# Rounding steps of two units interleaved in the fill, x loaded ahead of the constants, and a later wait in layer 4, in a fused five-convolution kernel

**Profile.** One profiled execution on the slowest core, in us unless ns is written; L12 is line 12 of the kernel. 1 busy time (PEld: TensorE's weight loads), 2 busy tenths in 40 slices (PEclk: granted clock), 3 DMA queues, 4 the chain that ended last, 5 costly groups with the idle time before them and its releaser, 6 DMA issues.

```text
span 456.3 us, 17287 instructions; the slowest of 8 cores (450.8 to 456.3 us)
## 1 busy us (share of the span) xinstructions
PE 429.7 (94%) x7848; PEld 173.5 (38%) x7848; DVE 283.8 (62%) x502; ACT 302.3 (66%) x478; POOL 73.2 (16%) x144
## 2 busy tenths in 40 slices
PE   0798999989999999999999999999999999999994
PEld 0242343333433443443433433443333443443351
DVE  4899899786674838476674848476666314151424
ACT  6897968895967769494957768494948161625420
POOL 0001250212300041112200150102222040112010
PEclk9989999989999999999999999999999999999999
DMA  7833311008061441608061432504030302021306
GB/s 201 233 109 96 96 49 49 1 1 188 4 150 39 57 132 44 146 3 186 4 150 40 72 117 43 146 3 117 4 95 1 94 2 82 15 54 44 84 14 184
DMA packets 15480, 35.92 MB, mean 79 GB/s; under 512 B 2224, under 2 KB 2992, under 8 KB 15408
## 3 DMA queue, kind: packets, MB, share of 16 engines
q1 hardware_dynamic: 15408, 34.83, 30.2%
HBM read 18.05 MB, written 16.78 MB: 76 GB/s over the span
## 4 chain that ended last, share of the span: by engine, by line
PE 86%; DVE 3%; ACT 3%; DMA 3%; issue 2%; POOL 1%; SPq 1%; DVEq 0%; POOLq 0%; ACTq 0%
PE psum L341 51%; PE psum L382 32%; PE psum L314 3%; DMA x_in<-in_x 2%; DMA out<-o 1%; POOL t L876 1%; DVE o L784 1%; ACT t L562 1%; ACT mag L500 1%; ACT low L508 0%; ACT dist L528 0%; DVE mag L704 0%; DVE mag L710 0%; ACT t L546 0%; DVE big L699 0%
## 5 line engine op out<-in xcount | busy, mean ns | idle before, releaser
L341 PE MATMUL psum<-t,w 64*64 64x512 f32 (+2 forms) x2112 | 232.3, 585 | 2.0 <-issue 2.0
L382 PE MATMUL psum<-t,w 32*32 32x512 f32 (+3 forms) x4224 | 150.0, 580 | 3.2 <-ACT t L546 1.7
L341 PEld LDWEIGHTS psum<-t,w 64*64 64x64 f32 x2112 | 78.7, 133 | 148.4 <-issue 144.6
L562 ACT ACTIVATE t<-psum,b 128x1024 f32<-128x1024 f32 (+33 forms) x48 | 51.5, 1103 | 118.0 <-PE psum L382 60.0
L382 PEld LDWEIGHTS psum<-t,w 32*32 32x32 f32 x4224 | 70.8, 103 | 73.2 <-issue 53.9
L582 ACT ACTIVATE hid<-logs,ml,norm 128x64 f32<-128x64 f32 (+31 forms) x256 | 89.3, 455 | 5.8 <-PE psum L341 5.8
L876 POOL TENSOR_SCALAR t<-t,cst 128x16 f32<-128x16 f32 (+3 forms) x96 | 35.2, 391 | 317.1 <-ACT t L562 240.9
L784 DVE SCALAR_TENSOR_TENSOR o<-psum,b_out,t 128x256 f32<-128x256 f32 (+31 forms) x126 | 51.5, 481 | 36.9 <-PE psum L341 20.1
L747 DVE TENSOR_SCALAR t<-psum,b 128x1024 f32<-128x1024 f32 (+16 forms) x25 | 23.1, 945 | 61.1 <-PE psum L341 33.5
L763 DVE SCALAR_TENSOR_TENSOR t<-psum,b,t 128x512 f32<-128x512 f32 x64 | 43.5, 743 | 18.3 <-PE psum L382 14.6
L685 DVE TENSOR_SCALAR mag<-mag 128x1032 bf16<-128x1032 bf16 (+2 forms) x34 | 18.8, 554 | 36.2 <-ACT mag L500 36.0
(11 more groups left out here) (49 smaller groups left out, 181.0 us busy)
## 6 DMA issues: line engine op xcount, KB each, us to landing
out<-o SPq DMA_DIRECT2D x64, 256.0 KB, 5.7
x_in<-in_x SPq DMA_DIRECT2D x31, 516.0 KB, 7.1
w<-in_w SPq DMA_DIRECT2D x4, 192.0 KB, 7.5
x_in<-in_x SPq DMA_DIRECT2D x2, 258.0 KB, 3.7
raw<-in_w SPq DMA_DIRECT2D x1, 192.0 KB, 2.7
cst<-in_const SPq DMA_DIRECT2D x1, 130.5 KB, 4.8
scl<-in_scalars SPq DMA_DIRECT2D x1, 1.5 KB, 4.7
ml<-in_mlp SPq DMA_DIRECT2D x1, 1.5 KB, 5.4
```

The lines of the kernel that those rows point to most:

```text
L341: mm = pe.matmul(put[HALF * z:HALF * (z + 1), 2 * band + p, lo:lo + n], big_w[lanes, band, dx], cols(src, lanes, 2 * band + z), start=begi ...
L382: mm = pe.matmul(put[at:at + QUAD, 2 * band + p, lo:lo + n], small_w[lanes, band, dx], cols(src, lanes, 2 * band + z), start=begin and dx ...
L562: a = act.activation(t[l][:, slots, PITCH + at:PITCH + at + m], banks(l, i)[:, slots, skip + off:skip + off + m], ACT.Relu, bias=b[:, l:l ...
```

**Starting point.**

| what | value |
|---|---|
| time, median of 3 runs | 456.39 us (455.25 to 456.79) |
| the profiled execution's own time | 458.3 us |
| span of its slowest core (core 4) | 456.3 us |
| spans of the 8 cores | 450.8 to 456.3 us |
| TensorE matmuls busy | 429.7 us (94%) |
| ScalarE busy | 302.3 us (66%) |
| VectorE busy | 283.8 us (62%) |
| GpSimd busy | 73.2 us (16%) |
| HBM over the span | 76 GB/s |

**Task.**

```python
def reference(x, ...):                                   # x: (32, 16, 256, 256) f32
    # layer 0: x and W rounded to posit(8, 1), 3x3 convolution, 16 to 16 channels, bias
    x = conv2d_same(positize(x, 8, 1), positize(W, 8, 1)) + b[None, :, None, None]
    # layers 1 and 2: residual blocks of two 3x3 convolutions
    for w1, b1, w2, b2 in blocks:
        x = conv2d_same(relu(conv2d_same(x, w1, b1)), w2, b2) + x
    # layer 3: a bias from relative positions
    rel = jnp.tril(idx[:, None] - idx[None, :]).astype(jnp.float32)
    pos = jnp.maximum(rel.max(axis=-1), jnp.abs(L_multiplier * init_L))[:, None]
    nd = jnp.log(jnp.abs(c * rel) + 1.0) / (jnp.log(jnp.abs(c * pos) + 1.0) + 1e-06)
    h = jax.nn.relu(nd[..., None] * W1[0] + b1)
    bias = jnp.einsum('qkm,mh->qkh', h, W2) + b2
    return x + bias.transpose(2, 0, 1)[None]

def posit_round(x, n, es):                               # n = 8, es = 1
    ax = jnp.clip(jnp.abs(x), 2.0 ** -12, 2.0 ** 12)
    e_tot = jnp.floor(jnp.log2(ax))
    k = jnp.floor(e_tot / 2)
    fbits = jnp.maximum(n - 1.0 - jnp.where(k >= 0, k + 2.0, -k + 1.0) - es, 0.0)
    frac = jnp.round((ax / 2 ** e_tot - 1.0) * 2 ** fbits) / 2 ** fbits
    return jnp.sign(x) * jnp.clip((1.0 + frac) * 2 ** e_tot, 2.0 ** -12, 2.0 ** 12)
```

**Change tried.** In the fill VectorE's eight steps of a unit become functions of their own, and those of neighbouring units alternate: while one unit ends (add, subtract, place), the next has its steps between. ScalarE's calls are ordered to match. VectorE takes over half of the first eviction of layer 0. The column `b_out`, which needs small matmuls of `flat`, is made after ScalarE's part of that eviction and no longer before it. Five small loads become one (`b`, `ml`, `scl` and `wm` are now slices of `cst`), which is issued behind the first four loads of x; the weights of layers 1 to 4 each get a semaphore, are waited for by their own layer, and are issued among the loads of x. The warming matmuls are 4 rounds ahead of the small matmuls and 2 ahead of layer 1, for 5, 3 and 2. Layer 4 waits for `hid` ahead of its bias matmuls, no longer ahead of its first pass.

```diff
@@ -45,7 +45,7 @@
 RING_I, BASE_I, TWICE_I = 12, 4, 4
 FILLING = 4
 SHARED = 1
-WARM = (5, 3, 2)
+WARM = (4, 2)
 RING_S = 8
 RING_Q = 12
 FLAT_I, FLAT_S = RING_I * PITCH, RING_S * PITCH
...
@@ -252,20 +253,17 @@
             sp.dma_start(raw[:], w0).then_inc(w0_landed, 16)
             load(0)
             load(1)
-            sp.dma_start(cst[:], consts).then_inc(consts_landed, 16)
-            sp.dma_start(scl[:], scalars).then_inc(consts_landed, 16)
-            sp.dma_start(ml[:], mlp[:, 0:3]).then_inc(consts_landed, 16)
-            sp.dma_start(b[:], biases).then_inc(consts_landed, 16)
-            sp.dma_start(wm[:], mlp[:, 3:]).then_inc(mlp_landed, 16)
             load(2)
             load(3)
-            sp.dma_start(w[1][:], ws[0]).then_inc(weights_landed, 16)
+            sp.dma_start(cst[:], consts).then_inc(consts_landed, 16)
+            sp.dma_start(w[1][:], ws[0]).then_inc(weights_landed[1], 16)
             load(4)
-            for l in range(2, NCONV):
-                sp.dma_start(w[l][:], ws[l - 1]).then_inc(weights_landed, 16)
             load(5)
+            sp.dma_start(w[2][:], ws[1]).then_inc(weights_landed[2], 16)
             load(6)
+            sp.dma_start(w[3][:], ws[2]).then_inc(weights_landed[3], 16)
             load(7)
+            sp.dma_start(w[4][:], ws[3]).then_inc(weights_landed[4], 16)
 
             for s in range(LAST + 2):
 
@@ -301,6 +299,7 @@
 
 
                 put = psum[:, TURN[4, c] % 2].rearrange("p g (r w) -> p g r w", w=WB)
+                pe.wait_ge(hid_ready, c + 1)
                 for band in range(BANDS):
                     m = lower_blocks(c, band)
                     for p in range(2):
@@ -450,8 +449,10 @@
                     to_aligned(0, i, q_rows, RING_Q)
                 elif l in (1, 3):
                     if l == 1 and i == 0:
-                        pe.wait_ge(weights_landed, 16 * (NCONV - 1))
+                        pe.wait_ge(weights_landed[1], 16)
                         pe.wait_ge(b_out_step, 2)
+                    if l == 3 and i == 0:
+                        pe.wait_ge(weights_landed[3], 16)
                     c = min(i, CHUNKS - 1)
                     pe.wait_ge(read_out[l - 1], c + 1)
                     if l == 1 and i == 0:
@@ -460,31 +461,31 @@
                         pe.wait_ge(doubled[l - 1], (c + 1) // 3)
                     to_shifted(l, i)
                 elif l == 2:
+                    if i == 0:
+                        pe.wait_ge(weights_landed[2], 16)
                     pe.wait_ge(masked[1], i + 2)
                     to_aligned(2, i, t_rows[1], RING_S)
                 else:
-                    pe.wait_ge(hid_ready, i + 1)
+                    if i == 0:
+                        pe.wait_ge(weights_landed[4], 16)
                     pe.wait_ge(masked[3], i + 2)
                     to_aligned(4, i, t_rows[3], RING_S)
 
 
             pe.wait_ge(w0_landed, 16)
-            pe.wait_ge(q_ready, 2)
+            pe.wait_ge(q_ready, 3)
             keep_warm(0, WARM[0])
             pe.wait_ge(flat_ready, 1)
-            pe.wait_ge(mlp_landed, 16)
             for quad in range(SLOTS):
                 mm = pe.matmul(psum[QUAD * quad:QUAD * (quad + 1), 1, 0, 0:1], wm[0:HALF, :], flat[0:HALF, :],
                                start=True, stop=True, skip_group_check=True)
             mm.then_inc(flat_done, 1)
-            pe.wait_ge(q_ready, 3)
-            keep_warm(0, WARM[1])
             pe.wait_ge(cleared, 1)
             for s in range(-1, LAST + 1):
                 for l, i in order_of(s):
                     if (l, i) == (1, 0):
                         pe.wait_ge(b_out_step, 2)
-                        keep_warm(1, WARM[2])
+                        keep_warm(1, WARM[1])
                     conv(l, i)
 
         @block.scalar
@@ -545,7 +546,7 @@
                     act.wait_ge(read_out[2], c - 2)
                 act.activation(chunk_i(0, c)[:, 0:2], banks_by_row(0, c)[:, 0:2], ACT.Identity, bias=b[:, 0:1], scale=1.0
                                ).then_inc(read_out[0], 1)
-                if c == 0 or c >= FILLING:
+                if c >= FILLING:
                     act.activation(chunk_i(0, c)[:, 2:4], banks_by_row(0, c)[:, 2:4], ACT.Identity, bias=b[:, 0:1], scale=1.0
                                    ).then_inc(read_out_band1[0], 1)
 
@@ -586,53 +587,53 @@
             act.wait_ge(w0_landed, 16)
             magnitude(0)
             lower(0)
-            sign(0)
             act.wait_ge(middle_ready, 1)
             distance(0)
             magnitude(1)
+            sign(0)
             lower(1)
+            distance(1)
+            sign(1)
             magnitude(2)
-            sign(1)
-            distance(1)
+            lower(2)
             distance(2)
             magnitude(3)
-            lower(2)
+            sign(2)
             distance(3)
-            sign(2)
-            act.wait_ge(consts_landed, 64)
+            lower(3)
+            magnitude(4)
+            sign(3)
+            distance(4)
+            lower(4)
+            act.wait_ge(consts_landed, 16)
             act.activation(flat[:], ml[:, 1:2], ACT.Relu).then_inc(flat_ready, 1)
-            lower(3)
-            sign(3)
-            magnitude(4)
-            lower(4)
+            magnitude(5)
             sign(4)
+            lower(5)
+            evacuate_aligned(0)
             act.activation(b_out[:, 0:1], b[:, 4:5], ACT.Identity, bias=ml[:, 2:3], scale=1.0).then_inc(b_out_step, 1)
             act.wait_ge(b_out_step, 1)
             act.wait_ge(flat_done, 1)
             act.activation(b_out[:, 1:2], psum[:, 1, 0, 0:1], ACT.Identity, bias=b_out[:, 0:1], scale=1.0).then_inc(b_out_step, 1)
-            magnitude(5)
-            distance(4)
             distance(5)
-            evacuate_aligned(0)
             magnitude(6)
-            lower(5)
             sign(5)
+            lower(6)
             distance(6)
             magnitude(7)
-            lower(6)
-            sign(6)
             evacuate_shifted(1, 0)
             evacuate_aligned(1)
             distance(7)
+            sign(6)
             lower(7)
             sign(7)
+            magnitude(8)
+            lower(8)
+            evacuate_shifted(1, 1)
             act.activation(absc[:, 0:1], scl[:, 0:1], ACT.Abs).then_inc(ln_step, 1)
             act.activation(absc[:, 1:2], scl[:, 1:2], ACT.Abs, scale=scl[:, 2:3]).then_inc(ln_step, 1)
-            magnitude(8)
-            evacuate_shifted(1, 1)
             evacuate_aligned(2)
             distance(8)
-            lower(8)
             sign(8)
             magnitude(9)
             lower(9)
@@ -679,62 +680,100 @@
             def clip(u):
                 if u > len(PARTS):
                     return
-                n = unit(u)[1]
-                m, e = mag[:, u % MBUFS, 0:n], exps[:, u % 2, 0:n]
+                m = mag[:, u % MBUFS, 0:unit(u)[1]]
                 dve.wait_ge(mag_ready, u + 1)
                 dve.tensor_scalar(m, m, LOWEST, HIGHEST, ALU.max, ALU.min).then_inc(clipped, 1)
+
+            def exponent(u):
+                if u > len(PARTS):
+                    return
+                n = unit(u)[1]
                 dve.wait_ge(clipped, u + 1)
-                dve.tensor_scalar(e, m.bitcast(U16), 0x7F80, None, ALU.bitwise_and).then_inc(exps_ready, 1)
-
-            def step(u):
+                dve.tensor_scalar(exps[:, u % 2, 0:n], mag[:, u % MBUFS, 0:n].bitcast(U16), 0x7F80, None, ALU.bitwise_and
+                                  ).then_inc(exps_ready, 1)
+
+            def sticky(u):
                 if u > len(PARTS):
                     return
                 n = unit(u)[1]
-                m, e, f, g = mag[:, u % MBUFS, 0:n], exps[:, u % 2, 0:n], dist[:, u % 2, 0:n], big[:, 0:n]
-                odd = low[:, u % 2, 0:n]
+                m = mag[:, u % MBUFS, 0:n].bitcast(U16)
+                dve.wait_ge(clipped, u + 1)
+                dve.wait_ge(sticky_ready, u + 1)
+                dve.tensor_tensor(m, m, low[:, u % 2, 0:n], ALU.bitwise_or).then_inc(odd_ready, 1)
+
+            def precision(u):
+                if u > len(PARTS):
+                    return
+                f = dist[:, u % 2, 0:unit(u)[1]]
                 dve.wait_ge(dist_ready, u + 1)
 
                 dve.tensor_scalar(f, f, FIRST_REGIME, NO_FRACTION, ALU.add, ALU.min).then_inc(prec_ready, 1)
+
+            def shift(u):
+                if u > len(PARTS):
+                    return
+                n = unit(u)[1]
                 dve.wait_ge(prec_ready, u + 1)
-                dve.tensor_tensor(g, f.bitcast(BF16), e.bitcast(BF16), ALU.mult).then_inc(big_ready, 1)
-                dve.wait_ge(sticky_ready, u + 1)
-                dve.tensor_tensor(m.bitcast(U16), m.bitcast(U16), odd, ALU.bitwise_or).then_inc(odd_ready, 1)
+                dve.tensor_tensor(big[:, 0:n], dist[:, u % 2, 0:n].bitcast(BF16), exps[:, u % 2, 0:n].bitcast(BF16), ALU.mult
```

(158 more changed lines are left out.)

**Effect.** Change in run time: -1.2%.

The changed kernel takes 450.79 us, median of 4 runs, against 456.37 us before: a ratio of 0.9879, with a 95% interval of 0.9862 to 0.9897, so about 5.5 us faster (4.7 to 6.3). One of its four runs, 498.01 us, ran with a lowered clock on one die; such runs are left out of every ratio and of every time given from here on, by which the changed kernel takes 450.58 us and the kernel before 456.04 (the median of 17 runs made beside the experiments). In the profiled execution the slowest core is core 5, with 449.2 us.

The account below looks back on a forecast made before the run. TensorE was taken to set the time, through how early its chain starts and which holes close. From 456.4 us, 3.7 us for layer 4 and 1.8 us for the fill came off, giving 450.9 us, range 447.0 to 454.0 us.

Parts of the forecast that it names:

- 3.7 us in layer 4: Layer 4's first tile: moving the wait to the bias matmuls removes the 2.00 us wait and 1.69 us of slower pass.
- 1.8 us in the fill: Fill: layer 1 starting about 1 us earlier and its second tile 1.5 to 2 us earlier, taken as 1.8 us.
- the clock came back with the hole: Layer 4's first pass: 5.36 us at granted clock 0.72 returns to 3.67 us once the wait moves, a 1.69 us gain.
- The step that failed: Start of the fill: third x load issues some 2.4 us earlier, so the first convolution comes about 2.5 to 3 us earlier.
- one step of 1.10 us for the eviction: Fill, after the first convolution: half of its eviction, one 1.10 us step, leaves ScalarE for VectorE.
- The loss in the fill: Ahead of layer 1: warming rounds, 2.84 us, wait for the output's bias column, so layer 1 starts only about 1 us earlier.
- The second tile: Layer 1's second tile, which waited 1.73 us for an eviction, comes 1.5 to 2 us earlier.

**Why the prediction was right in its total and wrong in one term.**

The forecast was 450.9 us, made of 3.7 us in layer 4 and 1.8 us in the fill (the start, up to the first tiles of layer 1); 450.79 us was measured, and 450.58 us without the run of 498.01 us. The kernel before took 456.04 us in the 17 runs made beside the experiments.

**Layer 4 is the main cause, as forecast.** Before, TensorE stood idle for 2.00 us ahead of layer 4's first tile, until ScalarE had written `hid`, and the pass behind that hole took 5.36 us where an equal pass just ahead of it took 3.67. Those rows add up to 3.7 us. With only that wait moved to the bias matmuls, the kernel before took 452.7 us, 3.3 less; with only that wait put back, the changed kernel took 454.4 us, 3.8 more. That is six to seven tenths of the gain, shown from both sides. The pass that now runs ahead of the wait, 3.67 us, lasts longer than the hole did, so nothing is left to wait for, and on the core looked through ScalarE's load behind it brought no new hole of over 0.25 us.

**That the clock came back with the hole also held.** The granted clock was 0.72 in the stretch behind the hole (it moves between the levels of 1.2 and 2.4 GHz, so 0.72 is a mix of both), and is 1.00 without it. The hole was on all eight cores; the slower pass was on five of them before, and on three with the wait put back. The metric takes the slowest core, so a clock lost on some cores counts: the wait cost 3.3 to 3.8 us for a hole of 2.0. "TensorE: Matmul & The Clock Gate" of the Trainium skill (section "The HAM clock gate") says that trace events show the gate at only two settings and that the number of matmuls that one kernel runs slowly at its start varies from run to run. Here, behind the same hole, it varied between the cores of one run and between runs, passes of 3.67 us and of 5.36 us, which agrees with that.

**The step that failed is what carries the fill's gain.** The prediction said that the third load of x, issued about 2.4 us earlier, brings the first convolution 2.5 to 3 us forward. In the median over the cores it came 1.1 us forward (22.6 to 21.6 us), and part of that is the difference between executions: the old fill started it at 21.9 us in another kernel, the new fill at 21.4 and 21.1 us in two. The loads had no part in the time: moved ahead alone in the kernel before they gave 456.14 us for 456.04, and put back behind the constants in the changed kernel 450.59 us for 450.58. I had read the chain of one core, the slowest. Only three of eight cores waited on the third load; the others hung on the second, and ScalarE has steps for 3.2 us between the start on the second load and that on the third in any case.

**What carries it instead is the half eviction moved to VectorE, within the new order of steps.** With the eviction back on ScalarE the changed kernel took 453.25 us, 2.7 more by the medians and 2.2 by the ratios, though with one run only 0.7 us above; so it was no faster than the old fill with layer 4's wait moved (452.7 us). What the alternating steps, the fewer warming rounds and the split waits for the weights bring by themselves was not tried. The prediction counted one step of 1.10 us for the eviction, and it said that the warming rounds wait for the bias column behind it. What it left out is the price of that: each microsecond ahead of this column lengthens a hole on TensorE, from 1.8 to 2.1 us up to 2.8 to 3.1 us, and the hole takes the clock with it on more cores, six of eight for three.

**The loss in the fill was of the right kind.** The prediction had layer 1 starting only 1 us earlier, because the warming rounds wait for the bias column behind the eviction. In the median over cores layer 1's first tile started 0.6 us earlier (27.7 to 27.1 us), behind a hole of 1.8 to 2.1 us; that is no more than two executions of the old fill differ (27.7 and 27.0 us). The second tile is clearer: 36.9 and 36.1 us with the old fill, 35.6, 35.0 and 35.1 us with the new one, so some 1.2 us earlier, where 1.5 to 2 us was forecast. With warming rounds that need not wait, the kernel took 449.55 us, so that wait costs 1.0 us. It was called a shift and is also a clock loss: in the changed kernel three cores ran the start of layer 1 below full clock, without the wait none did. The prediction also priced the two warming rounds at 2.84 us from the slowest core, which ran them at the lower clock; the seven others took 1.52 us.

The fill as a whole is worth 1.7 us (the changed kernel with layer 4's wait put back, against the kernel before) to 2.1 us (450.58 us, against the old fill with that wait moved), for a forecast of 1.8. That term was right in size, for reasons half of which do not hold: the load's share was zero and the eviction's was larger. That the two errors cancelled is luck.

**What to carry to other kernels.**

A wait belongs directly ahead of the first instruction that needs it, not at the head of the stage: here one pass of 3.67 us in between covered a hole of 2.0 us, and gave back the hole and the clock behind it. Before a load is credited with a gain, look at several cores and at the engine that consumes it: if that engine has other steps ahead of the data, an earlier landing buys nothing. And when small helper results (here a bias column) move behind a larger step, ask which engine waits for them, as warming work that waits for one of them can leave the engine at the lower clock at the moment it was meant for, here on three of eight cores.

**What the runs showed of the hardware that was not expected.**

- Nearly the same hole does not cost the same on every core. In the changed kernel all eight cores had a hole of 1.8 to 2.1 us ahead of the warming rounds; on five the clock from 26 to 32 us stayed at 1.00, on three it was 0.72 to 0.79, and from the start of layer 1's first tile to that of the next tile 5.3 us passed on the former and 5.6 to 6.6 us on the latter. The same fill and holes, in the kernel with layer 4's wait put back, lowered the clock of one core only.
- With both halves of the first eviction on ScalarE, a hole of 2.76 us ahead of the warming rounds left one core at a clock of 0.50 from 26 to 32 us, in spite of the 2.84 us of matmuls in them; on two others with a hole of 2.76 us the clock stayed at 1.00.
- With two more loads of x directly behind it, the second load of x landed later on six of eight cores, by 0.4 us in the mean (8.4 to 8.8 us); on core 3 by 0.88 us. The other kernels fall in line: ScalarE could begin on it at 8.9 and 8.7 us with two loads of x behind it, at 8.3 and 8.3 us with the constants behind it.
